# Attention and routing kernel: one transfer for each part of q and k, and a choice and placing cut into pieces

## The diff under test

Each part of q and of k is now stored by one transfer, as soon as that part is made; its source is read once for each place that the part takes in the stack. For that, BLOCKS has each part at places of even pitch, and the rows of the two weight products are ordered by feature and then head. SyncE's order of issue is new: heads of group 2, the stores of q and k with the load of q among them, the load of k, then heads of group 3 and the denominators. GpSimd makes the last part of k at (1, 0) in place of (1, 2). The choice of experts is cut into three pieces between the maxima, the ranks move to group 2, the placing is cut into three pieces, and the scatters move: five at the end of the step and three at the start of the next.

```diff
--- before.py
+++ after.py
@@ -16,7 +16,7 @@
 PARTS = 3
-BLOCKS = ((0, 0, 0, 1, 1, 2), (0, 1, 2, 0, 1, 0))
+BLOCKS = ((2, 1, 0, 0, 0, 1), (0, 0, 0, 2, 1, 1))
 MAX_ROW = 48
 HALF = 64
 STACK = 3
@@ -313,17 +313,19 @@
             sp.dma_start(vup[:, 0:H // 2], v_up[0:H // 2].rearrange("h l d -> l h d")).then_inc(s_w, 16)
             sp.dma_start(vup[:, H // 2:H], v_up[H // 2:H].rearrange("h l d -> l h d")).then_inc(s_w, 16)
-            def store_parts(b, w):
-
-                sp.wait_ge(s_parts, 2 * b.num + w + 1)
-                for place, p in enumerate(BLOCKS[w]):
-                    sp.dma_start(parts_dram[w][b.buf][place].rearrange("d h t -> h d t"), qk_parts[w][:, p, :])\
-                      .then_inc(s_pst[w][b.buf], 16)
+            def store_part(b, w, p):
+
+                sp.wait_ge((s_hi, s_mid, s_parts)[p], 2 * b.num + w + 1)
+                places = [n for n, part in enumerate(BLOCKS[w]) if part == p]
+                pitch = places[1] - places[0] if len(places) > 1 else 1
+                dst = parts_dram[w][b.buf][places[0]:places[-1] + 1:pitch].rearrange("n d h t -> (d h) n t")
+                src = qk_parts[w][:, p:p + 1, :].to_broadcast([P, len(places), T])
+                sp.dma_start(dst, src).then_inc(s_pst[w][b.buf], 16)
             def load_stack(b, w):
                 parts, stack = parts_dram[w][b.buf], (q_stack, k_stack)[w][b.buf]
-                sp.wait_ge(s_pst[w][b.buf], len(BLOCKS[w]) * 16 * (b.round + 1))
+                sp.wait_ge(s_pst[w][b.buf], PARTS * 16 * (b.round + 1))
                 sp.wait_ge(s_zero[b.buf], 1)
                 wait(sp, s_sc, exps(b.plus(-STACK), QUADS - 1, EB - 1))
                 for e in range(2):
@@ -346,25 +348,21 @@
                     sp.dma_start(w13[:, :, F:2 * F], w3.rearrange("x e f -> e x f")).then_inc(s_ew, 16)
                     sp.dma_start(w2s[:].rearrange("p x c e -> p (x c) e"), w2.rearrange("x (c p) e -> p (x c) e", p=P))\
                       .then_inc(s_ew, 16)
-                if far.exists:
-                    store_parts(far, 0)
-                    if not prev.exists:
-                        store_parts(far, 1)
                 if prev.exists:
                     store_heads(prev, 2)
+                if far.exists:
+                    for w, p in ((0, 0), (0, 1), (1, 0), (0, 2), (1, 1)):
+                        store_part(far, w, p)
+                    load_stack(far, 0)
+                    store_part(far, 1, 2)
+                    load_stack(far, 1)
+                if prev.exists:
                     store_heads(prev, 3)
-                if far.exists:
-                    load_stack(far, 0)
-                if prev.exists:
                     sp.wait_ge(s_hd[prev.buf], QUAD * 16 * (prev.round + 1))
                     wait(sp, s_ht, prev.num)
                     sp.dma_start(denom[:], heads_dram[prev.buf][:, D, :].rearrange("h (c t) -> h c t", c=D))\
                       .then_inc(s_den[prev.buf], 16)
                     sp.dma_start(numer[:], heads_dram[prev.buf][:, 0:D, :]).then_inc(s_num[prev.buf], 16)
-                if far.exists:
-                    if prev.exists:
-                        store_parts(far, 1)
-                    load_stack(far, 1)
                 if prev.exists:
                     sp.wait_ge(s_rd, prev.num + 1)
                     sp.dma_start(recip_dram[prev.buf].rearrange("h (c t) -> h c t", c=D), rden[:])\
@@ -433,7 +431,7 @@
             ones_in_stack(pool, 0)
             def step(b):
-                prev, far, done = b.plus(-1), b.plus(2), b.plus(-2)
+                prev, far, done, late = b.plus(-1), b.plus(2), b.plus(-2), b.plus(-3)
                 if isinstance(b.num, int) and 0 < far.num < STACK:
                     ones_in_stack(pool, far.num)
@@ -453,9 +451,12 @@
                         wait_apart(pool, s_exp, exps(b, g, 2 * v + 1), s_passed_pool)
                         pool.affine_select(out=blocks, in_=blocks, compare_op=ALU.is_ge, fill=0.0, base=0,
                                            pattern=pattern, channel_multiplier=-1).then_inc(s_tri, 1)
-                    place = TRI * g + v - (TRI * QUADS - TT * TOP)
-                    if place >= 0 and done.exists:
-                        scatter(place)
+                    slot = TRI * g + v
+                    first = TRI * (QUADS - 1) if b.exists else TRI * QUADS - TT * TOP
+                    if slot >= first and done.exists:
+                        scatter(done, slot - first)
+                    if slot < TT * TOP - TRI and late.exists and prev.exists:
+                        scatter(late, TRI + slot)
                 def last_part(w):
@@ -463,7 +464,7 @@
                     pool.tensor_tensor(qk_parts[w][:, 2, :], qk_rest[w][:], qk_parts[w][:, 1, :], ALU.subtract)\
                         .then_inc(s_parts, 1)
-                def scatter(n):
+                def scatter(done, n):
                     if n == 0:
                         wait_apart(pool, s_rows, done.num + 1, s_passed_pool)
@@ -476,7 +477,7 @@
                 for g in range(QUADS):
                     for v in range(TRI):
                         clear_future(g, v)
-                        if (g, v) in ((0, 4), (1, 2)) and far.exists:
+                        if (g, v) in ((0, 4), (1, 0)) and far.exists:
                             last_part(g)
                         if (g, v) == (1, 4) and done.exists:
@@ -641,7 +642,7 @@
                     for i in range(TT):
                         last = pe.matmul(misc[:, X * i:X * i + X], x1T[:, P * i:P * i + P], wg[:], start=True, stop=True)
                     last.then_inc(s_lg, 1)
-                if (g, k) == (1, 9) and done.exists:
+                if (g, k) == ((2, 3) if b.exists else (1, 9)) and done.exists:
                     pe.wait_ge(s_oh, done.num + 1)
                     n = 0
@@ -728,7 +729,7 @@
                             w = int(k == 6)
                             act.wait_ge(s_proj, 2 * far.num + w + 1)
                             before = far.plus(-1)
-                            wait(act, s_pst[w][before.buf], len(BLOCKS[w]) * 16 * (before.round + 1))
+                            wait(act, s_pst[w][before.buf], PARTS * 16 * (before.round + 1))
                             act.activation(qk_parts[w][:, 0, :], misc[:], ACT.Copy).then_inc(s_hi, 1)
                         if ob.exists and k == 1 and og % 2 == 0:
                             act.wait_ge(s_pv, quad(ob, og) + 1)
@@ -743,7 +744,7 @@
                         if (g, k) == (1, 3) and done.exists:
                             act.wait_ge(s_x1t, done.num + 1)
                             act.activation(x1T[:], misc[:], ACT.Copy).then_inc(s_x1tc, 1)
-                        if (g, k) == (1, 8) and done.exists:
+                        if (g, k) == ((2, 0) if b.exists else (1, 8)) and done.exists:
                             act.wait_ge(s_gap, done.num + 1)
                             act.activation(odds[:], gap[:], ACT.Exp).then_inc(s_odds, 1)
                         if (g, k) == (0, 3) and done.exists:
@@ -764,7 +765,7 @@
                 return ap.rearrange("p (g e d) -> p e g d", e=2, d=D)
             def in_order(ap):
-                return ap.rearrange("p (e g d) -> p e g d", e=2, d=D)
+                return ap.rearrange("p (d e g) -> p e g d", e=2, d=D)
             for n, (dst, src, scale) in enumerate([
                 (in_order(wqT[:]), by_parity(misc[:, 0:P]), SC), (woutT[:], misc[:, P:2 * P], 1.0),
                 (qtlT[:], misc[0:L, 2 * P:3 * P], 1.0),
@@ -787,7 +788,7 @@
             dve.wait_ge(s_plan0, 3)
             CHOICE, PLACE = 4, 8
-            def choose(b):
+            def choose_largest(b):
                 n = 4 + CHOICE * b.num
                 dve.wait_ge(s_lg, b.num + 1)
@@ -796,11 +797,19 @@
                 for i in range(TT):
                     last = dve.max(top[:, i], logits[:, i])
                 last.then_inc(s_ch, 1)
+
+            def choose_index(b):
+
+                n = 4 + CHOICE * b.num
                 dve.wait_ge(s_ch, n + 2)
                 dve.tensor_tensor(gap[:], top[:, :, 1], top[:, :, 0], ALU.subtract).then_inc(s_gap, 1)
                 for i in range(TT):
                     last = dve.max_index(top_at[:, i], top[:, i], logits[:, i])
                 last.then_inc(s_ch, 1)
+
+            def choose_mark(b):
+
+                n = 4 + CHOICE * b.num
                 dve.wait_ge(s_ch, n + 3)
                 dve.tensor_copy(top_f[:], top_at[:, :, 0:TOP]).then_inc(s_ch, 1)
                 dve.wait_ge(s_ch, n + 4)
@@ -818,7 +827,7 @@
                 dve.wait_ge(s_ro, n + 1)
                 dve.tensor_tensor(base[:], base[:], misc[:, TT * X:TT * X + X], ALU.add).then_inc(s_rr, 1)
-            def place(b):
+            def place_rows(b):
                 n = PLACE * b.num
                 for j in range(TOP):
@@ -827,6 +836,10 @@
                 dve.wait_ge(s_ro, n + 2)
```

(24 more changed lines are left out.)

## The program it belongs to

```python
Q = (x @ Wq.T).reshape(b, t, h, d)                    # h = 16, d = 8
latent_k, latent_v = x @ Wk_down.T, x @ Wv_down.T     # 64 wide
q_lat = einsum('bthd,hdl->bthl', Q, q_to_latent)
logits = einsum('bthl,bsl->bhts', q_lat, latent_k) / sqrt(64)
attn = softmax(where(causal, logits, -1e30))
heads = einsum('bhtl,hld->bthd', einsum('bhts,bsl->bhtl', attn, latent_v), v_up)
x = layernorm(x + heads.reshape(b, t, h * d) @ Wout.T)
top_logits, sel = top_k(x @ w_gate, 2); probs = softmax(top_logits)
y_e = (silu(x @ w1[e]) * (x @ w3[e])) @ w2[e]
out = layernorm(x + sum(probs * y_sel))
```

## The kernel as it stood

| | before |
|---|---|
| median of 3 runs, us | 1195.66 |
| lowest and highest run, us | 1188.19, 2581.01 |
| the profiled execution: time, us | 1193.19 |
| the profiled execution: span, us | 1191.4 |
| mean granted TensorE clock | 0.856 |
| busy: TensorE matmul, VectorE, ScalarE, GpSimd | 73%, 60%, 50%, 45% |

### Profiler output for the unedited kernel

The page is one execution under the profiler, slowest core; times in us unless marked ns, Lnnn a source line. Parts: engine busy times, 40 slices in busy tenths (PEclk is TensorE's granted clock), DMA queues, the critical chain, the costliest instruction groups (busy, mean ns, idle before and its releaser), DMA issues. The chain is left out here.

```text
span 1191.4 us, 23945 instructions
## 1 busy us (share of the span) xinstructions
PE 873.2 (73%) x7455; PEld 447.5 (38%) x7456; DVE 714.8 (60%) x1753; ACT 597.4 (50%) x1355; POOL 541.2 (45%) x706
## 2 busy tenths in 40 slices
PE   3466867888778679687786887988239999999800
PEld 1223333434334334343343343322216666666500
DVE  2565657668668667685685766822245555555455
ACT  1115646646556456474564564654015555555537
POOL 3103324454554545544544445355335555555651
PEclk9958889879889899898897898876559999999955
DMA  3435268264363462643634526121112222222295
GB/s 94 87 77 116 69 156 210 74 157 122 84 174 90 119 142 84 147 119 81 172 92 118 136 68 155 36 72 56 49 55 77 73 73 74 72 73 71 60 258 165
DMA packets 122395, 125.33 MB, mean 105 GB/s; under 512 B 23979, under 2 KB 102317, under 8 KB 119232
## 3 DMA queue, kind: packets, MB, share of 16 engines
q1 hardware_dynamic: 113856, 107.22, 36.1%
q0 software_dynamic: 8448, 16.93, 4.6%
HBM read 59.13 MB, written 64.69 MB: 104 GB/s over the span
## 5 line engine op out<-in xcount | busy, mean ns | idle before, releaser
L710 ACT ACTIVATE probs<-score 128x512 f32<-128x512 f32 x640 | 364.4, 599 | 330.3 <-PE score L524 327.7
L848 DVE TENSOR_REDUCE part_max<-maxs 128x8 f32<-128x1024 f32 x320 | 386.0, 1217 | 229.0 <-PE maxs L576 227.9
L454 POOL TENSOR_SCALAR_AFFINE_SELECT probs<-probs 128x512 f32<-128x512 f32 (+1 forms) x320 | 175.0, 547 | 400.7 <-ACT probs L710 397.8
L549 PE MATMUL maxs<-k_stack,q_stack 48*128 48x512 bf16 (+3 forms) x1024 | 233.5, 335 | 130.1 <-DMA k_stack<-parts_k 117.2
L524 PE MATMUL score<-q_stack,k_stack 51*128 51x512 bf16 (+3 forms) x1024 | 265.1, 332 | 17.8 <-ACT probs L710 10.1
L601 PE MATMUL attn<-probs,v_aug 128*32 128x512 f32 (+3 forms) x2048 | 219.0, 504 | 1.8 <-POOL probs L454 1.8
L1099 POOL DMA_INDIRECT expert_results<-res,res_to x136 | 133.7, 983 | 120.9 <-DVE res_to L1228 101.5
L549 PEld LDWEIGHTS maxs<-k_stack,q_stack 48*128 48x128 bf16 x1024 | 73.5, 99 | 295.7 <-DMA k_stack<-parts_k 121.6
L574 PE MATMUL maxs<-ahead,rows_of 64*128 64x256 bf16 (+1 forms) x640 | 164.1, 276 | 0.0
L472 POOL DMA_INDIRECT expert_rows<-image,row_i x128 | 127.9, 999 | 41.8 <-issue 28.2
L1135 PE MATMUL psH<-w,rowsT 128*128 x272 | 141.3, 601 | 4.9 <-ACT rowsT L1179 4.6
(11 more groups left out here) (153 smaller groups left out, 1021.0 us busy)
## 6 DMA issues: line engine op xcount, KB each, us to landing
heads<-heads_out SPq DMA_DIRECT2D x64, 256.0 KB, 2.6
parts_q<-q_parts SPq DMA_DIRECT2D x96, 128.0 KB, 2.4
parts_k<-k_parts SPq DMA_DIRECT2D x96, 128.0 KB
q_stack<-parts_q SPq DMA_DIRECT2D x32, 384.0 KB, 5.9
k_stack<-parts_k SPq DMA_DIRECT2D x32, 384.0 KB, 6.4
rows<-expert_rows SPq DMA_DIRECT2D x136, 65.0 KB
ya<-expert_results SPq DMA_DIRECT2D x32, 256.0 KB, 5.4
x<-_attn_hidden_states_dram SPq DMA_DIRECT2D x16, 256.0 KB, 3.0
```

Source lines behind the costliest of these rows:

```text
L454: pool.affine_select(out=blocks, in_=blocks, compare_op=ALU.is_ge, fill=0.0, base=0, pattern=pattern, channel_multiplier=-1).then_inc(s_tr ...
L549: pe.matmul(bank[:, c0:c0 + P * (i + 1)], qs[lo:lo + MAX_ROW, HP * g + pr, P * i:P * i + P], ks[lo:lo + MAX_ROW, HP * g + pr, 0:P * (i + 1 ...
L710: act.activation(probs[:, g % 2, k, :], score[:, k % 2], ACT.Exp).then_inc(s_exp, 1)
L848: dve.tensor_reduce(part_max[:, kind, :, at:at + 4], maxs[:, (g * MB + m) % 2].rearrange("p c (i t) -> p c i t", t=P), AX.X, ALU.max)\
```

## Expected

The prediction took TensorE to set the pace in attention, running dry once per batch for the k stack; 1193 - 117 (wait) - 20 (clock) + 45 (denominators' trip) gave about 1100 us, range 1062 to 1140, with 0.94 for faster.

## Measured

Change in run time: +1.4%.

| | before | after |
|---|---|---|
| median, us | 1191.93 (4 runs) | 1208.51 (4 runs, 1205.52 to 1212.1) |
| the profiled execution: time and span, us | 1193.19, 1191.4 | 1206.81, 1204.7 |
| mean granted TensorE clock | 0.856 | 0.854 |

The ratio of the times is 1.0136, with a 95% interval of 1.0083 to 1.019: the kernel became slower by 1.4%, less than 2% but beyond the interval. One run of the kernel before took 2581.01 us; it is counted in the median and left out of the ratio.

What follows compares the result with a forecast made beforehand.

Steps and rivals of the forecast that it cites:

- The wait for the k stack, 117 us, ends: At the fourth head group's start TensorE waits 7.3 us, 16 times, for k's load; issued some 10 us earlier, saving 117 us at most.
- The clock gives 20 us back: Behind TensorE's idle stretch, matmuls run at clock 0.70 instead of 1.00; ending this saves about 1.5 us, 15 times, some 20 us.
- The denominators' trip: Store heads, load, reciprocal, store, load again; starting behind both stack loads, it delays the fourth group's output projection, costing about 45 us.
- The strongest way to the other side: The trip becomes late by the full 7 us and more, TensorE idles in the fourth group, clock falls: 1190 us; no separate chance.
- The choice in pieces: VectorE's choice of experts in three pieces removes short bunches only; the prediction counted nothing for it.

## Looking back

### Why the prediction was wrong

The forecast was about 1100 us, 8% faster; the kernel took 1208.51 us, 1.4% slower (ratio 1.0136, 1.0083 to 1.019). The main cause is one line of the new order of issue: the store of head group 3 now stands behind the load of the k stack. ScalarE may begin to overwrite the heads buffer (from which a batch's attention results are stored), early in group 2, only when all four heads stores of the batch before have landed, and so it stood 7.5 us in each of 13 batches, 97.6 us in all. TensorE's waits for ScalarE's exponentials went from 10.1 us to 94.6 us. With that store issued ahead of the stack loads and nothing else altered the kernel took 1140.55 us, 5.1% less than the kernel before.

- *The wait for the k stack, 117 us, ends.* Nearly right: it fell to 18.4 us, all of it while the pipeline fills. That the queue made the stack late is borne out: fewer and shorter stores alone, in the old order and with the parts made when they were before, took this wait to 84.0 us and the time down by 3.4%.
- *The clock gives 20 us back.* It gave none, as TensorE's idle stretch only moved: in 534 to 542 us of the changed kernel's profile it had 1.99 us of work at a granted clock of 0.75, and the clock was 0.69 in the ten us after. Over the whole span the mean was 0.854 against 0.856; in the twelve steady batches (between the fourth and the last load of the k stack) it was 0.86 against 0.89, and about the same matmuls took 462.2 us instead of 449.6 us. Where most of the idle time did go, the term was still too large: these matmuls took 438.6 us with the store moved and 441.3 us with the denominators' loads moved as well, 8 to 11 us less than before in twelve batches, where the prediction counts 20 us in fifteen.
- *The denominators' trip, now behind both stack loads, costs 3 us a batch.* This is the step that failed. It followed only one user of the moved transfers, their path to the denominators. The store of heads has a second one: it sets the heads buffer free for ScalarE. The prediction has no term for it, and it was the one that held the pipeline, at 7.5 us a batch; while it did, VectorE never waited for the denominators. The leg of the trip that the prediction quotes, 4.9 us in which SyncE waits for the store of the reciprocals, shrank to 1.2 us (19.1 us over 16). Once the store of heads was moved ahead, the forecast cost appeared, on VectorE's reciprocal rather than at the output projection: 39.8 us in 13 batches, 3.1 us each. With the denominators' loads moved too, this wait was gone and the kernel took 1108.43 us, near the forecast of 1100 us, but in an order in which the trip no longer starts behind both stack loads.
- *The strongest way to the other side was this trip, late by 7 us, with 1190 us.* The delay had about this size, but it came from the release of the heads buffer and not from the trip, so it is by luck that 1190 us lies near the measured time. ScalarE's wait for all four stores stands in the source of the kernel before, where the change could be read against it.
- *The choice in pieces counts for nothing.* With choice, placing and scatters put back the time was 1204.61 us (ratio 1.0068, 1.003 to 1.0105, which overlaps the 1.0083 to 1.019 of the full change). It is not the main cause; the 0.7% between the two ratios, about 8 us, may be its cost and is not resolved.

Two runs separate the wait from the late landing. With the order left as changed but ScalarE's wait narrowed to the stores of groups 0 to 2, the kernel took 1161.98 us (ratio 0.966, against 1.0136 for the full change and 0.9487 with the store moved). So the wait alone was worth 46.5 us by the times, or 4.8%, about 57 us, by the ratios. They allow for the kernel before having taken 1191.93 us beside the full change and 1199.43 us beside this run. The other 21 us down to 1140.55 us go with the earlier landing of the store, which also brings the denominators sooner: VectorE's wait for them was 53.2 us there and 39.8 us with the store moved.

The store explains why nothing was gained; it does not by itself explain why the time rose. In the twelve steady batches the wait for the k stack, 80.3 us, went, and 77.7 us more of wait for ScalarE came, so the two nearly cancel. Yet these batches take 30.2 us more, 2.5 us each. Of that, 12.6 us are matmul time at the lower mean clock and 17.6 us are more time without a matmul. The largest new piece there is TensorE's wait for VectorE's combined row maxima, 17.1 us in these batches (20.2 us in the whole kernel, against 0.8 us before). It is not an effect of ScalarE's wait, as it is still 20.4 us with the store moved. The choice in pieces is at most a part of it, as it is 12.1 us with the choice put back. With the merged stores alone in the old order it is 1.2 us. Which of the other moves brings it, no run isolates.

### What to carry to other kernels

When transfers change places in one queue, list for each that moves back both who reads what it brings and who waits for its source to be free, and find for each the moment at which it needs it. A semaphore that counts several stores makes the first writer wait for the last of them; put the small stores and loads that gate an engine ahead of the large loads, or give each slot its own count. And a removed wait is worth its time and its clock only if nothing else was due within the stretch that it covered.

### What the runs showed of the hardware

- Small transfers behind large ones in one queue landed late. The 256 KB store of heads took 6.5 us to land behind the 768 KB load of the k stack, and 2.4 to 2.5 us in the kernel before, where it was issued ahead of the loads; the 128 KB store of k's last part took 6.3 us behind the load of the q stack (median of four batches), and the 128 KB store of q's last part, with no load ahead of it, 1.7 us. The 32 KB load of the denominators landed after 7.1 us behind the load of the k stack (median of three, with the store moved) and after 2.1 us in the changed kernel, where SyncE issues it only once the last heads store has landed. The Trainium skill, "DMA: Bandwidth & Descriptors", section "Queues, rings and completion order", states that descriptors of one row are consumed in ring order on each DMA engine; by that rule the descriptors of such a store are taken up only behind those issued before them, and these times agree.
- A store that reads its source three times (384 KB) landed in 2.5 us, about the 2.4 us of one 128 KB store. The merged stores of q cost SyncE 0.37 us each to issue in the changed kernel and 0.49 us in the old order, where they go out back to back (medians); each of the old stores, addressed as 16 heads of 8 features, cost 0.60 us. Merging by repeating the source showed no cost in these runs; behind the load of the q stack such a store of k took 5.7 us to land, as long as the smaller stores beside it (5.5 and 6.1 us).
